# Fewer fillers at the head of a decoder layer's TensorE stream, and a new order of its steps on four engines

## The edit

Only the order strings change. No step is added or taken away but for fillers: 173 in all where there were 192. At the head of PE, 13 fillers stand before `means:0` where 30 stood, 14 before `means:1` where 18 stood, and `means:2` moves ahead of `in_q:0`. On DVE `mean_w:0` moves ahead of `in_peak:0`, and `round:2` ahead of `out_peak:0`. On ACT `turn_w:0` and `round:1` move ahead of `in_u:1`, `round:2` ahead of `sigmoids:0`, and `g:1` ahead of `whigh`. In the experts many pieces of `fc1`, `fc2`, `gelu`, `high`, `low` and `combine` trade places with their neighbours.

```diff
@@ -134,58 +134,58 @@
 
 ORDER = {
     "PE": """
-        warm:30 means:0 warm:18 turn_w:0 means:1 warm:16 in_q:0 in_deq:0 means:2 turn_w:1 warm:1 if:0 warm:13 in_q:1
-        g:0 in_deq:1 warm:2 o:0 ctx:0 warm:6 ctx:1 warm:7 turn_w:2 warm:6 out_q:0 turn_small warm:1 res:0 warm:3
-        vw:0 if:1 gram:0 warm:10 sum_w:0 vw:1 mlp_q:0 warm:2 gate0:0 gate1:0 warm:5 gate2:0 warm:2 gate3:0 gram:1
-        warm:20 z_q0:0 z_q1:0 z_q2:0 z_q3:0 warm:4 down:0 g:1 sum_w:1 warm:22 x1:0 warm:2 scores:0 o:1 turn:0
-        attend:0 warm:20 x2:0 warm:2 fc1:0:0 fc1:0:1 router:0 fc1:0:2 fc1:0:3 out_q:1 fc1:1:0 fc1:1:1 res:1 fc2:0:0
-        fc1:1:2 turn_gates:0 fc2:0:1 fc1:1:3 bias2:0 fc2:0:2 fc2:0:3 fc1:2:0 fc1:2:1 fc2:1:0 fc1:2:2 mlp_q:1 fc2:1:1
-        gate0:1 gate1:1 fc1:2:3 fc2:1:2 fc2:1:3 gate2:1 fc1:3:0 fc1:3:1 gate3:1 fc2:2:0 fc1:3:2 fc1:3:3 fc2:2:1
-        fc2:2:2 fc2:2:3 fc2:3:0 z_q0:1 z_q1:1 z_q2:1 z_q3:1 fc1:4:0 fc1:4:1 down:1 fc1:4:2 fc1:4:3 fc2:3:1 fc2:3:2
-        fc2:3:3 fc1:5:0 fc1:5:1 x1:1 fc1:5:2 fc1:5:3 scores:1 fc1:6:0 fc1:6:1 turn:1 attend:1 fc1:6:2 fc1:6:3
-        fc2:4:0 fc1:7:0 fc2:4:1 fc2:4:2 fc2:4:3 x2:1 fc1:7:1 fc1:7:2 fc2:5:0 fc1:7:3 fc2:5:1 fc1:8:0 fc2:5:2
...
+        warm:13 means:0 warm:14 means:1 turn_w:0 warm:13 means:2 warm:5 in_q:0 in_deq:0 turn_w:1 warm:1 if:0 warm:17
+        g:0 in_q:1 ctx:0 warm:1 o:0 ctx:1 warm:14 turn_w:2 in_deq:1 warm:3 out_q:0 turn_small warm:1 res:0 warm:3
+        if:1 vw:0 gram:0 warm:10 sum_w:0 vw:1 mlp_q:0 warm:2 gate0:0 warm:1 gate1:0 warm:5 gate2:0 warm:2 gate3:0
+        gram:1 warm:20 z_q0:0 z_q1:0 z_q2:0 z_q3:0 g:1 warm:2 down:0 sum_w:1 warm:23 x1:0 warm:2 scores:0 warm:1
+        turn:0 attend:0 o:1 warm:18 x2:0 warm:2 fc1:0:0 fc1:0:1 router:0 fc1:0:2 fc1:0:3 out_q:1 fc1:1:0 fc1:1:1
+        res:1 fc2:0:0 fc1:1:2 turn_gates:0 fc1:1:3 fc2:0:1 fc2:0:2 bias2:0 fc2:0:3 fc1:2:0 fc1:2:1 fc2:1:0 fc2:1:1
+        mlp_q:1 fc2:1:2 gate0:1 gate1:1 fc1:2:2 fc2:1:3 fc1:2:3 fc1:3:0 gate2:1 gate3:1 fc1:3:1 fc2:2:0 fc2:2:1
+        fc1:3:2 fc1:3:3 fc2:2:2 fc2:2:3 fc2:3:0 z_q0:1 z_q1:1 z_q2:1 z_q3:1 fc1:4:0 fc1:4:1 down:1 fc1:4:2 fc1:4:3
+        fc2:3:1 fc2:3:2 fc2:3:3 fc1:5:0 fc1:5:1 x1:1 fc1:5:2 fc1:5:3 scores:1 fc1:6:0 fc1:6:1 turn:1 attend:1
+        fc1:6:2 fc2:4:0 fc2:4:1 fc1:6:3 fc1:7:0 fc2:4:2 fc2:4:3 x2:1 fc1:7:1 fc2:5:0 fc1:7:2 fc1:7:3 fc2:5:1 fc2:5:2
...
     "ACT": """
-        in_u:0 round:0 in_u:1 round:1 turn_w:0 in_q:0 in_deq:0 sigmoids:0 turn_w:1 g:0 round:2 o:0 ctx:0 out_var:0
-        ctx:1 turn_w:2 out_q:0 in_deq:1 in_q:1 turn_small res:0 mlp_var:0 mlp_q:0 gate0:0 gate1:0 gate2:0 gate3:0
-        zsq0:0 zsq1:0 zsq2:0 zsq3:0 sigmoids:1 quant_z:0 z_q0:0 z_q1:0 z_q2:0 z_q3:0 whigh:1:0 whigh:1:1 whigh:0:0
-        x1:0 g:1 whigh:0:1 softmax:0 turn:0 gelu_table o:1 whigh:0:2 whigh:0:3 out_var:1 x2:0 x2_t:0 gelu:0:0
-        gelu:0:1 gelu:0:2 gelu:0:3 router:0 out_q:1 gelu:1:0 gelu:1:1 res:1 turn_gates:0 mlp_var:1 gelu:1:2 gelu:1:3
-        whigh:1:2 gelu:2:0 gelu:2:1 whigh:1:3 mlp_q:1 gelu:2:2 gate0:1 gate1:1 gelu:2:3 zsq0:1 gate2:1 gelu:3:0
-        gate3:1 gelu:3:1 zsq1:1 zsq2:1 zsq3:1 gelu:3:2 gelu:3:3 quant_z:1 z_q0:1 z_q1:1 z_q2:1 z_q3:1 gelu:4:0
...
+        in_u:0 round:0 turn_w:0 round:1 in_u:1 in_q:0 in_deq:0 round:2 sigmoids:0 turn_w:1 g:0 ctx:0 o:0 out_var:0
+        ctx:1 turn_w:2 out_q:0 turn_small in_deq:1 in_q:1 res:0 mlp_var:0 mlp_q:0 gate0:0 gate1:0 gate2:0 gate3:0
+        zsq0:0 zsq1:0 zsq2:0 zsq3:0 sigmoids:1 quant_z:0 z_q0:0 z_q1:0 z_q2:0 z_q3:0 g:1 whigh:0:0 whigh:0:1
+        whigh:1:0 whigh:1:1 x1:0 softmax:0 turn:0 gelu_table whigh:0:2 o:1 whigh:0:3 out_var:1 x2:0 x2_t:0 gelu:0:0
+        gelu:0:1 gelu:0:2 gelu:0:3 out_q:1 router:0 gelu:1:0 gelu:1:1 res:1 turn_gates:0 mlp_var:1 gelu:1:2 gelu:1:3
+        whigh:1:2 gelu:2:0 gelu:2:1 whigh:1:3 mlp_q:1 gate0:1 gate1:1 gelu:2:2 zsq0:1 gelu:2:3 gate2:1 zsq1:1
+        gate3:1 gelu:3:0 gelu:3:1 zsq2:1 zsq3:1 gelu:3:2 gelu:3:3 quant_z:1 z_q0:1 z_q1:1 z_q2:1 z_q3:1 gelu:4:0
...
     "DVE": """
-        means:0 in_u:0 means:1 in_peak:0 mean_w:0 in_var:0 round:0 mean_w:1 means:2 in_q:0 in_peak:1 round:1
-        in_deq:0 mean_w:2 in_var:1 if:0 in_q:1 swish:0 scan:0 gain:0 o:0 out_peak:0 round:2 out_var:0 out_q:0
-        key_masks res:0 in_deq:1 mlp_peak:0 mlp_var:0 if:1 gram:0 mlp_q:0 vw:0 vw:1 total_w:0 gate0:0 gate1:0
-        gate2:0 gate3:0 zsq0:0 zsq1:0 zsq3:0 zsq2:0 z_var:0 z_inv:0 quant_z:0 gram:1 scale_w:0 swish:1 down:0 x1:0
-        wlow:0:0 scan:1 total_w:1 scores:0 wlow:0:1 scale_w:1 gain:1 turn:0 ln2:0 o:1 x2:0 out_peak:1 out_var:1
...
+        means:0 in_u:0 mean_w:0 in_peak:0 in_var:0 means:1 round:0 mean_w:1 means:2 in_q:0 round:1 in_peak:1
+        mean_w:2 in_deq:0 in_var:1 if:0 in_q:1 swish:0 scan:0 gain:0 o:0 round:2 out_peak:0 out_var:0 out_q:0
+        key_masks res:0 mlp_peak:0 in_deq:1 mlp_var:0 if:1 gram:0 mlp_q:0 vw:0 total_w:0 vw:1 gate0:0 gate1:0
+        gate2:0 gate3:0 zsq2:0 zsq0:0 zsq3:0 zsq1:0 z_var:0 z_inv:0 quant_z:0 swish:1 gram:1 scale_w:0 down:0 x1:0
+        wlow:0:0 scan:1 total_w:1 scores:0 scale_w:1 wlow:0:1 gain:1 turn:0 ln2:0 o:1 x2:0 out_peak:1 out_var:1
...
     "Pool": """
...
-        low:6:1 low:6:2 low:7:0 low:7:1 low:7:2 low:8:0 low:8:1 low:8:2 low:9:0 low:9:1 low:9:2 final:0 low:10:0
-        low:10:1 low:10:2 low:11:0 low:11:1 low:11:2 low:12:0 low:12:1 low:12:2 low:13:0 low:13:1 low:13:2 low:14:0
+        low:6:1 low:6:2 low:7:0 low:7:1 low:7:2 low:8:0 low:8:1 low:8:2 low:9:0 low:9:1 low:9:2 low:10:0 low:10:1
+        low:10:2 final:0 low:11:0 low:11:1 low:11:2 low:12:0 low:12:1 low:12:2 low:13:0 low:13:1 low:13:2 low:14:0
         low:14:1 low:14:2 low:15:0 low:15:1 final:1""",
 }
```

More of the change, by code:

```diff
@@ new lines @@
+        mlp_q:1 fc2:1:2 gate0:1 gate1:1 fc1:2:2 fc2:1:3 fc1:2:3 fc1:3:0 gate2:1 gate3:1 fc1:3:1 fc2:2:0 fc2:2:1
+        fc1:3:2 fc1:3:3 fc2:2:2 fc2:2:3 fc2:3:0 z_q0:1 z_q1:1 z_q2:1 z_q3:1 fc1:4:0 fc1:4:1 down:1 fc1:4:2 fc1:4:3
+        fc2:3:1 fc2:3:2 fc2:3:3 fc1:5:0 fc1:5:1 x1:1 fc1:5:2 fc1:5:3 scores:1 fc1:6:0 fc1:6:1 turn:1 attend:1
+        fc1:6:2 fc2:4:0 fc2:4:1 fc1:6:3 fc1:7:0 fc2:4:2 fc2:4:3 x2:1 fc1:7:1 fc2:5:0 fc1:7:2 fc1:7:3 fc2:5:1 fc2:5:2
+        fc1:8:0 fc2:5:3 fc1:8:1 router:1 fc1:8:2 fc2:6:0 fc1:8:3 fc2:6:1 fc2:6:2 fc1:9:0 fc1:9:1 fc2:6:3 fc1:9:2
@@ L152 @@
+        fc1:9:3 fc2:7:0 fc2:7:1 fc2:7:2 fc1:10:0 fc1:10:1 fc2:7:3 fc1:10:2 turn_gates:1 fc1:10:3 fc1:11:0 fc2:8:0
+        fc2:8:1 fc2:8:2 fc2:8:3 fc1:11:1 fc1:11:2 bias2:1 fc2:9:0 fc1:11:3 fc2:9:1 fc2:9:2 fc2:9:3 fc1:12:0 fc1:12:1
+        fc2:10:0 fc1:12:2 fc2:10:1 fc2:10:2 fc1:12:3 fc1:13:0 fc2:10:3 fc1:13:1 fc2:11:0 fc1:13:2 fc2:11:1 fc1:13:3
+        fc2:11:2 fc2:11:3 fc1:14:0 fc1:14:1 fc2:12:0 fc2:12:1 fc2:12:2 fc1:14:2 fc2:12:3 fc1:14:3 fc1:15:0 fc2:13:0
         fc2:13:1 fc1:15:1 fc2:13:2 fc2:13:3 fc1:15:2 fc1:15:3 fc2:14:0 fc2:14:1 fc2:14:2 fc2:14:3 fc2:15:0 fc2:15:1
@@ L160 @@
-        whigh:1:2 gelu:2:0 gelu:2:1 whigh:1:3 mlp_q:1 gelu:2:2 gate0:1 gate1:1 gelu:2:3 zsq0:1 gate2:1 gelu:3:0
-        gate3:1 gelu:3:1 zsq1:1 zsq2:1 zsq3:1 gelu:3:2 gelu:3:3 quant_z:1 z_q0:1 z_q1:1 z_q2:1 z_q3:1 gelu:4:0
-        gelu:4:1 gelu:4:2 gelu:4:3 gelu:5:0 gelu:5:1 x1:1 gelu:5:2 gelu:5:3 softmax:1 turn:1 gelu:6:0 gelu:6:1
-        gelu:6:2 gelu:6:3 gelu:7:0 x2:1 gelu:7:1 gelu:7:2 gelu:7:3 x2_t:1 gelu:8:0 gelu:8:1 gelu:8:2 gelu:8:3
-        router:1 gelu:9:0 gelu:9:1 gelu:9:2 high:8:0 high:8:1 high:8:2 high:8:3 gelu:9:3 gelu:10:0 gelu:10:1
@@ L165 @@
[L165 to L169, removed]
@@ L170 @@
-    "DVE": """
-        means:0 in_u:0 means:1 in_peak:0 mean_w:0 in_var:0 round:0 mean_w:1 means:2 in_q:0 in_peak:1 round:1
-        in_deq:0 mean_w:2 in_var:1 if:0 in_q:1 swish:0 scan:0 gain:0 o:0 out_peak:0 round:2 out_var:0 out_q:0
-        key_masks res:0 in_deq:1 mlp_peak:0 mlp_var:0 if:1 gram:0 mlp_q:0 vw:0 vw:1 total_w:0 gate0:0 gate1:0
-        gate2:0 gate3:0 zsq0:0 zsq1:0 zsq3:0 zsq2:0 z_var:0 z_inv:0 quant_z:0 gram:1 scale_w:0 swish:1 down:0 x1:0
-        wlow:0:0 scan:1 total_w:1 scores:0 wlow:0:1 scale_w:1 gain:1 turn:0 ln2:0 o:1 x2:0 out_peak:1 out_var:1
-        x2_lo:0 out_q:1 router:0 wlow:0:2 weigh:0 res:1 mlp_peak:1 mlp_var:1 bias2:0 combine:0 mlp_q:1 wlow:1:0
[L177 to L183, removed]
@@ new lines @@
+        whigh:1:2 gelu:2:0 gelu:2:1 whigh:1:3 mlp_q:1 gate0:1 gate1:1 gelu:2:2 zsq0:1 gelu:2:3 gate2:1 zsq1:1
+        gate3:1 gelu:3:0 gelu:3:1 zsq2:1 zsq3:1 gelu:3:2 gelu:3:3 quant_z:1 z_q0:1 z_q1:1 z_q2:1 z_q3:1 gelu:4:0
+        gelu:4:1 gelu:4:2 gelu:4:3 gelu:5:0 gelu:5:1 x1:1 gelu:5:2 gelu:5:3 softmax:1 turn:1 gelu:6:0 gelu:6:1
+        gelu:6:2 gelu:6:3 gelu:7:0 x2:1 gelu:7:1 gelu:7:2 x2_t:1 gelu:7:3 gelu:8:0 gelu:8:1 gelu:8:2 gelu:8:3
+        gelu:9:0 gelu:9:1 high:8:0 high:8:1 router:1 gelu:9:2 gelu:9:3 high:8:2 high:8:3 gelu:10:0 gelu:10:1
@@ new lines @@
+        high:9:0 gelu:10:2 high:9:1 gelu:10:3 high:9:2 high:9:3 gelu:11:0 turn_gates:1 high:10:0 gelu:11:1 high:10:1
```

(15 more changed lines are left out.)

## What the kernel has to compute

```python
def bitlinear(x, w, eps=EPS):
    xn = x * rsqrt(mean(x * x, axis=-1, keepdims=True) + eps)
    s = 127.0 / clip(max(abs(xn), axis=-1, keepdims=True), 1e-05, None)
    xq = clip(round(xn * s), -128.0, 127.0) / s
    ws = 1.0 / clip(mean(abs(w)), 1e-05, None)
    wq = clip(round(w * ws), -1.0, 1.0) / ws
    return xq @ wq.T

x = rmsnorm(hidden_states, attn_norm_w)
i = bitlinear(x, w_i)
f = lower_bound + (1.0 - lower_bound) * sigmoid(bitlinear(x, w_f))
i = swish(i) * (1.0 - f)
o = hgrn_scan(i, f)                       # h = f_t * h + i_t along the sequence
o = rmsnorm(o, g_norm_w) * swish(bitlinear(x, w_g))
residual = bitlinear(o, w_o) + hidden_states
h = rmsnorm(residual, mlp_norm_w)
gate, y = split(bitlinear(h, w_gate), 2, axis=-1)
attn = residual + bitlinear(swish(gate) * y, w_down)

x = layernorm(x + attn)
x = layernorm(x + softmax(mask(x @ ctx.T * scale)) @ ctx @ W.T + b)
# experts: top 2 of 8, H = 512
h = gelu(einsum('td,edh->eth', x, W1) + b1)
out = einsum('etd,te->td', einsum('eth,ehd->etd', h, W2) + b2, weights)
x = layernorm(x + out)
```

## Where the time went without the edit

| | |
|---|---|
| time, median of 3 runs | 185.53 us (184.65 to 186.47) |
| the profiled execution: its time, its span | 186.23 us, 184.3 us |
| busy share of the span: PE, DVE, ACT, POOL | 92%, 72%, 71%, 40% |
| fillers on PE (line 1518) | 192 of 1465 matmuls, 36.6 us busy |
| two sums of absolute values on DVE for the gate and down weights (lines 866, 868) | 0.93 us from 14.12, 0.51 us from 14.97 |
| longest wait of PE from 75 to 184 us | 0.7 us, for ACT line 808 |

### Profiler output for the unedited kernel

One profiled execution on the slowest core, in us unless ns is written; L12 is line 12 of the kernel. 1 busy time (PEld: TensorE's weight loads), 2 busy tenths in 40 slices (PEclk: granted clock), 3 DMA queues, 4 the chain that ended last, 5 costly groups with the idle time before them and its releaser, 6 DMA issues.

```text
span 184.3 us, 4090 instructions
## 1 busy us (share of the span) xinstructions
PE 169.5 (92%) x1465; PEld 120.3 (65%) x1465; DVE 132.1 (72%) x435; ACT 131.7 (71%) x310; POOL 72.9 (40%) x74
## 2 busy tenths in 40 slices
PE   6999889897989897999999999899999999999960
PEld 2567555673765573678869766577676877777860
DVE  0439967997797988865999779885968736436394
ACT  2547686905893997888987849956579969999800
POOL 5041222042213223124002256636638978767711
PEclk9999999999999999999999999999999999999996
DMA  3989940000000000000000000000000000200001
GB/s 112 257 250 335 335 108 0 0 4 0 0 4 0 2 0 0 0 5 0 0 4 0 2 0 4 0 0 4 0 4 2 5 2 0 60 0 4 0 0 57
DMA packets 11141, 7.17 MB, mean 39 GB/s; under 512 B 906, under 2 KB 10098, under 8 KB 11122
## 3 DMA queue, kind: packets, MB, share of 16 engines
q1 hardware_dynamic: 10162, 6.47, 12.3%
q10 hardware_dynamic: 960, 0.46, 0.9%
HBM read 6.40 MB, written 0.52 MB: 38 GB/s over the span
## 4 chain that ended last, share of the span: by engine, by line
PE 56%; DVE 7%; POOL 2%; ACT 2%; issue 2%; POOLq 0%; DVEq 0%; ACTq 0%
PE Y L1561 8%; PE H L1532 7%; PE H L1537 7%; PE H L1533 7%; PE Y L1565 5%; PE Y L1564 5%; PE Y L1563 5%; PE B L1344 2%; PE A L1489 1%; POOL rstd L586 1%; PE B L1446 1%; DVE bn L1004 1%; PE A L1446 1%; PE A L1478 1%; POOL wide L631 1%
## 5 line engine op out<-in xcount | busy, mean ns | idle before, releaser
L808 ACT ACTIVATE hid<-H,b_T,w_in_scale 128x512 f32<-128x512 f32 x64 | 47.1, 772 | 12.5 <-PE H L1537 12.3
L631 POOL TENSOR_TENSOR wide<-hid,h_hi 128x512 f16<-128x512 f32 x35 | 44.0, 1278 | 25.3 <-DVE h_hi L1207 14.9
L1518 PE MATMUL Y<-idle 128*128 128x384 bf16 x192 | 36.6, 339 | 0.0
L1564 PE MATMUL Y<-w_lo,h_hi 128*128 128x128 f16 x176 | 30.8, 219 | 0.0
L1565 PE MATMUL Y<-w_hi,wide 128*128 128x128 f16 x176 | 30.8, 219 | 0.0
L1563 PE MATMUL Y<-w_hi,h_hi 128*128 128x128 f16 x176 | 30.8, 219 | 0.0
L1518 PEld LDWEIGHTS Y<-idle 128*128 128x128 bf16 x192 | 19.5, 103 | 12.3 <-issue 2.6
L1532 PE MATMUL H<-x_hi,w_hi 128*128 128x512 f16 x64 | 24.3, 380 | 1.1 <-ACT hid L808 0.7
L1537 PE MATMUL H<-x_lo,w_hi 128*128 128x512 f16 x64 | 24.3, 379 | 0.1
L1533 PE MATMUL H<-x_hi,w_lo 128*128 128x512 f16 x64 | 24.2, 379 | 0.0
L1214 DVE TENSOR_TENSOR wide<-hid,h_hi 128x512 f16<-128x512 f32 x13 | 11.1, 864 | 13.4 <-ACT h_hi L816 13.3
(11 more groups left out here) (292 smaller groups left out, 340.2 us busy)
## 6 DMA issues: line engine op xcount, KB each, us to landing
w_sb<-in_L_ffn_W SPq DMA_DIRECT2D x8, 512.0 KB, 7.6
xt<-in_x SPq DMA_DIRECT2D x2, 256.0 KB, 5.1
out<-acc SPq DMA_DIRECT2D x4, 128.0 KB, 1.8
wraw<-in_L_attn_w_gate SPq DMA_DIRECT2D x1, 320.0 KB, 4.9
ctx<-in_ctx ACTq DMA_DIRECT2D x1, 256.0 KB, 5.1
ctx<-in_ctx SPq DMA_DIRECT2D x1, 256.0 KB, 5.5
wraw<-in_L_attn_w_down SPq DMA_DIRECT2D x1, 176.0 KB, 6.4
norm_w<-in_L_attn_attn_norm_w ACTq DMA_DIRECT2D x1, 64.0 KB, 4.3
```

What stands on the lines that cost most here:

```text
L631: v.tensor_tensor(h_lo[:, n % 2, c, 0:cols], hid[:, n % 2, c, 0:cols], h_hi[:, n % 2, c, 0:cols], ALU.subtract).then_inc(h_lo_pool, 1)
L808: a.activation(hid[:, n % 2, c, 0:cols], H[c % HBANKS][:, 0:cols], ACT.Gelu, scale=w_in_scale[:, g, 0, l:l + 1], bias=b1_T[:, e * CHUNKS + ...
L1518: t_.matmul(warm, idle[:, 0:P], idle[:, 0:3 * P], start=True, stop=True)
L1564: t_.matmul(bank, h_hi[:, n % 2, c, cols], w_lo[1][:, e, rows], start=False, stop=False)
```

## A guess before measuring

The prediction took the kernel's head to be bound by its own fillers. From 185.5 us it took off 2.9, giving 182.6, and added 0.2 for new small waits: 182.8 us, range 181.2 to 185.0.

## Measured

New time over old: 0.985, so faster.

The changed kernel takes 183.03 us (182.69 to 183.12, 4 runs) beside 185.74 us for the kernel before on the same chip: a ratio of 0.985, 95% interval 0.9815 to 0.9884. The profiled execution took 183.05 us with a span of 181.2 us, where that of before took 186.23 with 184.3.

A forecast was written before the change was run, and what follows sets the result against it.

The forecast's parts named there:

- The main cause: At the head, 30 fillers hold PE until 10.25 us though the first absolute sums are ready at 6.35, almost 4 us late.
- the scale matmul would gain 3.0 us: At the head, thirteen fillers end near 7.2 us in place of 10.25, so `means:0` gains 3.0 us.
- the late-landing weights: Down weights land near 11.2 us; after 0.5 us of summing DVE begins `in_q:0` at about 12.2, not 15.40: 3.2 us.
- 11.2 and 0.5 us: Predicted landing of the down weights (issued at 4.78, taking 6.4 us), and the summing behind it before `in_q:0`.
- TensorE's own stream: PE's fillers and turning after `means:0` bring it to `in_q:0` near 13.4 us, against 16.3: 2.9 us.
- 2.9 us into the recurrent block: The part of the head's gain taken to reach the recurrent block, from PE reaching `in_q:0` 2.9 us earlier.
- the moved steps in the middle: Recurrent block to experts: moved `g:1`, `o:1` and `round:2` go into shadows, counted as nought, give or take half a microsecond.
- reshuffled expert pieces: In the experts PE is full and passes the gain on; unit 1's pieces may open or close waits, 1 us either way.
- The 0.2 us that the forecast added for new waits: Allowance for new small waits, raising the predicted time from 182.6 to 182.8 us.
- The way to the other side: A wait delays PE's faster level; 27 later fillers cost 0.32 not 0.165 each, 4.2 us more, near 187.0; slower 0.05.

## Review

### Why the prediction was right

**The main cause.** Thirty fillers kept TensorE busy until 10.25 us while the first sums of absolute weights were ready at 6.35. Thirteen end before the sums are there, so the first scale matmul starts at 6.84, and the rest of the kernel follows. With thirty put back and all new orders kept, the kernel took 186.09 us, as before (ratio 0.9995, 0.9965 to 1.0025); with thirteen alone in the old kernel it took 183.28 us (ratio 0.9855), against 183.03 for the whole change. The gain is the one number; the reordering of steps on four engines carries none of it that could be measured.

**That the scale matmul would gain 3.0 us.** It gained 3.4, from 10.25 to 6.84. The forecast let the thirteen fillers end at 7.2, since in the trace before exactly the first thirteen ran at 0.32 us each and the rest at half of it. That boundary is no property of the kernel. In the changed kernel's trace the pace doubled at 4.99 us, in that of before at 7.23, so the thirteen ended at 6.57 and the wait for w_f, not the fillers, set the start. With thirteen fillers and the old orders the pace doubled at 6.59, the sum over w_f ran from 6.80 to 7.22, and the weight load of the scale matmul waited 0.38 us for it and started at 7.27: the landing set it again. 384 columns in 0.32 us are the clock's lower level, 1.2 GHz, in 0.16 us the higher one, 2.4 GHz; the column of the granted clock reads 1.00 at either pace, so the level here is read from the pace of the fillers. The page "TensorE: Matmul & The Clock Gate" of the Trainium skill, under "Back-to-back issue gap", gives for N columns about N/1.2 ns from one matmul to the next at the lower level and N/2.4 + 2.5 ns at the higher, by which an estimate for 384 columns is 320 and 162.5 ns. The traces agree: the loads come 0.32 us apart at the slow pace, and the fourteen fillers from 7.08 take 2.44 us of which the last alone is 0.33, so the others start (2.44 - 0.33) / 13 = 0.162 us apart.

**That the late-landing weights would let DVE begin the input's quantisation at about 12.2 us.** It began at 11.84, but not for that reason. The down weights, issued at 4.98, took 4.8 us instead of 6.4 and landed near 9.8, and DVE came to sum them only at 11.41: no landing held it. What it stood behind was the scale of w_g and w_o, whose matmul started at 9.87, and its own work after that. The forecast's own terms, 11.2 and 0.5 us, also make 11.7 and not 12.2.

**That TensorE's own stream would reach the quantised tiles near 13.4.** It did at 13.42, against 16.27. That it came out so closely is luck, as two misses cancelled: the fourteen fillers behind the scale matmul started at 7.08 and not at 7.5, and TensorE then waited 0.35 us, which the forecast did not have, for the sums over w_g and w_o. DVE takes those sums at 9.40, since its new order puts them behind the input's peaks and variances. From that second scale matmul on (9.87) TensorE ran on without a wait up to the quantised tiles. There was hardly any slack to hide a filler in: with twenty instead of thirteen at the head the scale matmul started 0.91 us later, the quantised tiles were reached 0.78 us later, and the kernel took 183.92 us, 0.9 more. The forecast took 2.9 us into the recurrent block; of the 3.41 us gained at the scale matmul 3.04 arrived (19.22 to 16.18 at the first dequantised input).

**That the moved steps in the middle and the reshuffled expert pieces would cost or bring nothing, give or take 1 us.** The sign of the error could not be told ahead, but its size was far smaller than allowed: from the first dequantised input to the last scaling of a tile it is 162.26 us in the old orders and 162.22 in the new. TensorE was busy 84.25 of the 85 us from 75 to 160 with both. The 0.2 us that the forecast added for new waits did not appear there; a new wait of 0.35 us came at the head instead. The median was 183.03 where 182.8 was said. The forecast took 2.7 us off 185.5; the medians differ by 2.71, from 185.74, so the rest is the base. That the size fits so closely is in part luck: the two profiled executions differ by 3.2 us, and executions of the kernel before vary by more than that misfit (184.74 to 187.34).

**The way to the other side.** The fear was that a real wait right where the clock rises would delay the rise and make the fillers behind it slow. The mechanism exists, but a wait of 0.26 us after the rise does not start it. A wait of 3.47 us before the rise does: with one filler at the head instead of thirteen, the sums' matmul had nothing in front of it, yet the pace doubled only at 10.99 us, the next fourteen fillers took 3.96 us instead of 2.44, and the kernel took 184.88 us, 1.85 more. Its profiled execution took 184.72 us, 1.67 more than that of the changed kernel; 0.55 us of this were a later landing of w_f, and the rest, about 1.1 us, is the slow pace.

**What stays open.** That thirteen make the executions agree better (0.4 us between the extremes of 4 runs, where the kernel before has 2.6 in 19) fits a clock that rises at different moments: a rise at 7.23 instead of 4.99 makes seven more fillers slow, an estimate of 7 x 0.16 = 1.1 us, which thirty fillers pass on and thirteen hide partly in the wait. But with thirty put back the extremes were only 1.1 us apart in 10 runs. And the spans of those 19 executions of the kernel before, the time in which its instructions run, lie only 1.6 us apart (182.9 to 184.5), so about 1 us of the 2.6 lies outside that span. How much of the 1.6 is the rise of the clock was not measured by itself. Nor was any count between thirteen and twenty, or between one and thirteen, so thirteen is not shown to be the best.

### What to carry to other kernels

Fillers that keep TensorE's clock up are an instruction like any other: here they held back the real matmul behind them. Count them so that they end just before the earliest arrival of what the matmul waits for. A short wait of TensorE there (0.26 us here) says that they no longer hold it back; no wait at all, with the input ready for 3.9 us, says that there are too many; and a long one (3.47 us, with a single filler) left the clock low for what came next. Where everything behind such a point is a chain on chip with fixed orders, test the one number first: here it alone gave a ratio of 0.9855 to the kernel before, against 0.985 for the whole change, and the new orders alone gave 0.9995.

### What the runs showed of the hardware

The moment at which TensorE's pace doubled, under the same unbroken stream of fillers from 3.39 us on, was 4.99, 5.63, 6.59, 6.91 and 7.23 us in five profiled executions (the start of the last weight load that came 0.32 us after the one before it). A head tuned by one trace is therefore tuned to one of these. The page "TensorE: Matmul & The Clock Gate" of the Trainium skill, under "What's actually happening", says that the number of slow matmuls at the start varies from run to run for the same kernel, and gives 6, 11 or 14; here it was six, eight, eleven, twelve and thirteen fillers, the one at which the pace doubled counted in, so the traces agree that it varies.

The landing of w_f varied too: the sum over it started at 5.87 to 6.92 us in the six traces. The time behind this did not vary so: in six executions with two sets of orders it was 162.22 to 162.26 us from the first use of the dequantised input (16 to 19 us) to the scaling of the last two tiles.
